# Eight steps written out, and modulation tables read where they stand

### What does this kernel compute?

```python
# layer 0: modulated key projection, per-token attention of 16 heads, modulated output projection
style = s @ aff_w.T + aff_b
w_mod = w[None] * style[:, None, :]
w_mod = w_mod * rsqrt(sum(w_mod * w_mod, axis=2) + EPS)[:, :, None]
kx = einsum('bni,boi->bno', x, w_mod) + b          # q = k = v = kx
A = softmax(einsum('bnhd,bnjd->bnhj', q, k) / sqrt(D))
out = modulated_linear(einsum('bnhj,bnjd->bnhd', A, v))   # o_w
x = x + out
# layer 1: modulated linear, clipped
x = x + clip(modulated(x, weight) * dcoefs + bias, -256, 256)
# layer 2: bottleneck 256 -> 64 -> 256, both weights scaled and shifted per sample
x = x + (relu(x @ w_down[b]) @ w_up[b] + x)
# layer 3: a low-rank layer whose factor U is decoded from the condition
U = (mu @ W_dec + b_dec).reshape(B, 257, 30)
x = x + (x @ (U @ V)[:, :-1] + (U @ V)[:, -1])
```

### What does the change do?

The loop is gone: bodies 2 to 5 are written out like the others, so step numbers are always constants. cur_a, cur_c and um_pad's per-step copies are dropped. GpSimd, ScalarE and VectorE read table_a and table_c at the step's columns. um_all becomes a view of the first 30 of 64 columns of a um_pad that holds all 16 samples, and TensorE reads its factors there. The waits on cur_a_set, cur_c_set and u_done go; each reader waits for the setup once, in its first step. The memset of um_pad covers 3,072 elements a partition, where two memsets covered 384 and 480.

```diff
-            with eng.Fori(0, (STEPS - 4) // 2) as m:
-                body(Step(2 * m + 2, 0, m + 1), "XKPSBC")
-                body(Step(2 * m + 3, 1, m + 1), "XKPSBC")
+            for i in range(2, STEPS - 2):
+                body(Step(i, i % 2, i // 2), "XKPSBC")
...
-        um_pad = sb("um_pad", [P, NB, KC + 1, HID])
+        um_pad = sb("um_pad", [P, B, KC + 1, HID])
+        um_all = um_pad[:, :, :, 0:RANK]
...
             pool.memset(um_pad[:, :, :, :], 0.0).then_inc(pads_done, 1)
-            pool.memset(um_all[:, :, KC, :], 0.0).then_inc(pads_done, 1)
...
-                styles = cur_c[:, c.par, col:col + 4].rearrange("p (k b) -> p b k", b=NB)
+                styles = table_c[:, c.i, col:col + 4].rearrange("p (k b) -> p b k", b=NB)
...
                 if "B" in stages:
-                    pool.wait_ge(cur_c_set, s.i + 1)
+                    if s.i == 0:
+                        pool.wait_ge(su_tab, 7)
                     wait(pool, c1_mm, 2 * s.i)
                     modulate(1, s, 0, wo_done)
...
             def prepare_a(a):
-                wait(dve, keys_ev, 4 * a.i)
-                dve.tensor_copy(cur_a[:, :], table_a[:, a.i, :]).then_inc(cur_a_set, 1)
-                dve.wait_ge(cur_a_set, a.i + 1)
                 wait(dve, k_mm, 2 * a.i)
                 for b in range(NB):
                     for c in range(KC):
                         dve.tensor_scalar(w_mod[0][:, b, c, :], w_t[:, 0, c, :],
-                                          cur_a[:, 2 * c + b:2 * c + b + 1], None, ALU.mult).then_inc(wk_done, 1)
+                                          table_a[:, a.i, 2 * c + b:2 * c + b + 1], None, ALU.mult).then_inc(wk_done, 1)
...
-            def take_matrices(s):
-
-                wait(dve, c5_mm, s.i)
-                dve.tensor_copy(cur_c[:, s.par, 16:17], table_c[:, s.i, 16:17]).then_inc(u_done, 1)
-                dve.tensor_copy(um_pad[:, :, :, 0:RANK], um_all[:, bass.ds(NB * s.i, NB), :, :]).then_inc(u_done, 1)
...
-            def take_columns(s):
-
-                wait(dve, y3_done, s.i - 1)
-                dve.tensor_copy(cur_c[:, s.par, 0:16], table_c[:, s.i, 0:16]).then_inc(cur_c_set, 1)
...
-                pe.wait_ge(u_done, 2 * (c.i + 1))
                 for k in range(KC):
                     for b in range(NB):
-                        mm(rest_banks(c)[HID * b:HID * (b + 1), 0, 0:N], um_pad[:, b, k, :],
+                        mm(rest_banks(c)[HID * b:HID * (b + 1), 0, 0:N], um_pad[:, NB * c.i + b, k, :],
                            x2[:, k, N * b:N * (b + 1)], start=(k == 0), stop=False, skip_group_check=True)
```

More of the change, by code:

```diff
@@ L52, in wait @@
 def wait(eng, sem, count):
-    if isinstance(count, int) and count <= 0:
+    if count <= 0:
         return
     eng.wait_ge(sem, count)
-def held(eng, *values):
-    return [v if isinstance(v, int) else eng.snap(v) for v in values]
 def cond_resid_kernel(nc, x, cond, ka_w, ka_b, k_w, k_b, oa_w, oa_b, o_w, o_b, w1, b1, la_w, la_b,
@@ L106, in cond_resid_kernel @@
         table_c = sb("table_c", [P, STEPS, 17])
-        cur_a = sb("cur_a", [P, 8])
-        cur_c = sb("cur_c", [P, 2, 17])
         w_t = sb("w_t", [P, LAYERS, KC, F])
@@ L112, in cond_resid_kernel @@
         v_rows = sb("v_rows", [P, F])
-        um_all = sb("um_all", [P, B, KC + 1, RANK])
+        um_pad = sb("um_pad", [P, B, KC + 1, HID])
         gcols = sb("gcols", [P, 5 * HID])
@@ L177, in rest_banks @@
         def rest_banks(c):
-            return pa if isinstance(c.i, int) and c.i == STEPS - 1 else pc
+            return pa if c.i == STEPS - 1 else pc
         ld_k = sem("ld_k")
@@ L227, in cond_resid_kernel @@
         su_m_ev = sem("su_m_ev")
-        cur_a_set = sem("cur_a_set")
         wk_done = sem("wk_done")
@@ L251, in cond_resid_kernel @@
         o_ev = sem("o_ev")
-        cur_c_set = sem("cur_c_set")
         wo_done = sem("wo_done")
@@ L257, in cond_resid_kernel @@
         gate_mul = sem("gate_mul")
-        u_done = sem("u_done")
         c1_mm = sem("c1_mm")
@@ L333, in load_gates @@
             def load_gates(s):
-                used, first = held(sp, 2 * s.i, NB * s.i)
-                rows = rows_dram[bass.ds(first, NB), :]
+                used, first = 2 * s.i, NB * s.i
+                rows = rows_dram[first:first + NB, :]
                 wait(sp, gate_mul, used)
@@ L350, in spread @@
             def spread(a):
-                evacuated, read, split, stored = held(sp, 4 * (a.i + 1), CH * (a.i - 1), a.i + 1, 64 * (a.uses + 1))
+                evacuated, read, split, stored = 4 * (a.i + 1), CH * (a.i - 1), a.i + 1, 64 * (a.uses + 1)
                 sp.wait_ge(keys_ev, evacuated)
@@ L358, in store_keys @@
                         .then_inc(st_keys[a.par], 16)
-                start = isinstance(a.i, int) and a.i == 0
+                start = a.i == 0
                 if not start:
@@ L364, in spread @@
                 wait(sp, g_mm, read)
-                if isinstance(a.i, int) and a.i == 1:
+                if a.i == 1:
                     sp.wait_ge(su_u, UCH)
@@ L389, in load_x @@
             def load_x(a):
-                first, used = held(sp, a.i * T, 2 * (a.i - 1))
-                rows = x_rows[bass.ds(first, T), :].rearrange("(q p) f -> p q f", p=P)
+                first, used = a.i * T, 2 * (a.i - 1)
+                rows = x_rows[first:first + T, :].rearrange("(q p) f -> p q f", p=P)
                 wait(sp, xt_mm, used)
@@ L399, in body @@
                     spread(following(s))
-                if isinstance(s.i, int) and s.i == 0:
+                if s.i == 0:
                     decoder_in()
@@ L410, in body @@
                     c = preceding(s)
-                    first, ready = held(sp, c.i * T, 2 * (c.i + 1))
-                    rows = out_rows[bass.ds(first, T), :].rearrange("(q p) f -> p q f", p=P)
+                    first, ready = c.i * T, 2 * (c.i + 1)
+                    rows = out_rows[first:first + T, :].rearrange("(q p) f -> p q f", p=P)
                     sp.wait_ge(out_ev, ready)
@@ L451, in _ @@
             pool.memset(um_pad[:, :, :, :], 0.0).then_inc(pads_done, 1)
-            pool.memset(um_all[:, :, KC, :], 0.0).then_inc(pads_done, 1)
             pool.memset(ones[:, :], 1.0).then_inc(pads_done, 1)
             left, right = (mask[96:98, side, :].rearrange("p (t g) -> p t g", t=2) for side in range(2))
-            pool.wait_ge(pads_done, 7)
+            pool.wait_ge(pads_done, 6)
             pool.memset(left, 1.0).then_inc(mask_base, 1)
@@ L498, in modulate_low_rank @@
                 pool.wait_ge(ld_gate, 32 * (c.i + 1))
-                if isinstance(c.i, int) and c.i == 0:
+                if c.i == 0:
                     pool.wait_ge(ld_up, 16 * NB)
@@ L574, in keys_evacuate @@
             def keys_evacuate(a):
-                if isinstance(a.i, int) and a.i == 0:
+                if a.i == 0:
                     act.wait_ge(ld_bias_k, 16 * 2)
@@ L582, in keys_evacuate @@
                     act.wait_ge(h_done, a.i)
-                act.wait_ge(cur_a_set, a.i + 1)
+                if a.i == 0:
+                    act.wait_ge(su_tab, 2)
                 for c in range(KC):
@@ L588, in keys_evacuate @@
                         act.activation(keys[:, c, t], pa[:, c, t], ACT.Identity, bias=biases[:, 3, c:c + 1],
-                                       scale=cur_a[:, 4 + 2 * c + b:5 + 2 * c + b]).then_inc(keys_ev, 1)
+                                       scale=table_a[:, a.i, 4 + 2 * c + b:5 + 2 * c + b]).then_inc(keys_ev, 1)
             def exponent(s, n):
@@ L599, in spread_diagonal @@
                 wait(act, av_mm, CH * s.i + n - 1)
-                if isinstance(s.i, int) and s.i == 0 and n == 0:
+                if s.i == 0 and n == 0:
                     act.wait_ge(diag_zero, 1)
@@ L613, in evacuate_l1 @@
                     act.activation(y[:, o, t], rest_banks(c)[:, o, t], ACT.Identity, bias=bias1[:, o:o + 1],
-                                   scale=cur_c[:, c.par, k:k + 1]).then_inc(c2_ev, 1)
+                                   scale=table_c[:, c.i, k:k + 1]).then_inc(c2_ev, 1)
             def body(s, stages):
                 c = preceding(s)
-                ends = isinstance(s.i, int) and s.i == STEPS - 1
+                ends = s.i == STEPS - 1
                 if "B" in stages:
@@ L629, in body @@
                 if "C" in stages:
-                    act.wait_ge(cur_c_set, c.i + 1)
+                    if c.i == 0:
+                        act.wait_ge(su_tab, 7)
                     wait(act, x2_done, 2 * c.i)
@@ L649, in body @@
                     wait(act, c6_mm, 2 * c.i)
-                    act.activation(y3[:, :], rest_banks(c)[:, 0, 0:N], ACT.Identity, bias=cur_c[:, c.par, 16:17])\
+                    act.activation(y3[:, :], rest_banks(c)[:, 0, 0:N], ACT.Identity, bias=table_c[:, c.i, 16:17])\
                         .then_inc(y3_done, 1)
@@ L729, in split_high @@
                 dve.wait_ge(keys_ev, 4 * (a.i + 1))
```

(28 more changed lines are left out.)

### Where does the old version spend its time?

The page is one execution under the profiler, slowest core; times in us unless marked ns, Lnnn a source line. Parts: engine busy times, 40 slices in busy tenths (PEclk is TensorE's granted clock), DMA queues, the critical chain, the costliest instruction groups (busy, mean ns, idle before and its releaser), DMA issues.

```text
span 366.4 us, 9655 instructions
## 1 busy us (share of the span) xinstructions
PE 292.9 (80%) x3981; PEld 227.8 (62%) x3981; DVE 254.9 (70%) x388; ACT 196.1 (54%) x278; POOL 136.2 (37%) x134
## 2 busy tenths in 40 slices
PE   4859675476979999989793987999989697869665
PEld 3616564263856886778473865887678466656444
DVE  0234587894999698979885599889988974782130
ACT  2404166514565687569651756496649645772021
POOL 8020313338824262436142453246415441423030
PEclk9989855559999889999895999898999986798899
DMA  5988967977853679478937594379848946001401
GB/s 165 378 202 183 229 138 190 250 126 160 189 151 116 116 206 224 135 171 197 227 94 163 147 226 134 50 193 236 206 68 217 214 128 141 18 2 24 128 6 59
DMA packets 61984, 56.84 MB, mean 155 GB/s; under 512 B 26760, under 2 KB 47160, under 8 KB 61814
## 3 DMA queue, kind: packets, MB, share of 16 engines
q1 hardware_dynamic: 61686, 55.99, 64.0%
q0 software_dynamic: 256, 0.22, 0.2%
HBM read 17.79 MB, written 8.92 MB: 73 GB/s over the span
## 4 chain that ended last, share of the span: by engine, by line
PE 29%; DVE 27%; issue 15%; SPq 13%; DMA 8%; POOL 4%; ACT 3%; DVEq 0%; POOLq 0%; ACTq 0%
PE psum L1075 8%; DMA o_t<-o_rows 6%; SPq L301 6%; PE psum L1029 5%; SPq L406 4%; PE psum L1085 3%; DVE o_rows L784 3%; DVE x L792 3%; DVE row_sum L762 3%; SPq L373 3%; DVE x_res L724 3%; DVE y L799 2%; DVE row_max L752 2%; DMA gram<-part_l 2%; DVE cur_a L712 2%
## 5 line engine op out<-in xcount | busy, mean ns | idle before, releaser
L605 ACT ACTIVATE diag<-z_t 32x512 f32<-32x512 f32 x128 | 96.9, 757 | 29.1 <-DVE z_t L772 26.4
L480 POOL TENSOR_TENSOR z<-z,row_inv 128x512 f32<-128x512 f32 x32 | 34.0, 1066 | 100.2 <-DVE row_inv L765 100.2
L1029 PE MATMUL psum<-gram 98*32 98x32 bf16 x2048 | 59.5, 305 | 9.2 <-DMA gram<-part_l 3.5
L1029 PEld LDWEIGHTS psum<-gram 98*32 98x32 bf16 x2048 | 57.1, 216 | 14.6 <-issue 10.8
L493 POOL TENSOR_TENSOR w_mod<-w_t,cur_c 128x1024 f32<-128x1024 f32 x16 | 31.9, 2013 | 46.9 <-DVE cur_c L823 46.9
L594 ACT ACTIVATE z<-z 128x512 f32<-128x512 f32 x32 | 24.6, 770 | 45.3 <-DVE z L755 45.2
L1045 PE MATMUL psum<-diag,keys_v 128*16 128x128 f32 x1024 | 37.3, 296 | 14.1 <-ACT diag L605 14.1
L1045 PEld LDWEIGHTS psum<-diag,keys_v 128*16 128x16 f32 x1024 | 28.1, 113 | 25.2 <-ACT diag L605 12.0
L1007 PE MATMUL psum<-x_t,w_mod 128*128 128x256 f32 x128 | 38.4, 465 | 5.9 <-issue 5.7
L792 DVE SCALAR_TENSOR_TENSOR x<-psum,cur_c,x_res 128x256 f32<-128x256 f32 x32 | 29.7, 1023 | 18.4 <-PE psum L1075 18.0
L1075 PE MATMUL psum<-o_t,w_mod 128*128 128x256 f32 x128 | 32.4, 410 | 8.1 <-DMA o_t<-o_rows 6.9
(11 more groups left out here) (118 smaller groups left out, 398.1 us busy)
## 6 DMA issues: line engine op xcount, KB each, us to landing
gram<-part_h SPq DMA_DIRECT2D x48, 256.0 KB, 5.4
gram<-part_m SPq DMA_DIRECT2D x32, 256.0 KB, 6.7
x_in<-in_x_dram SPq DMA_DIRECT2D x8, 512.0 KB, 9.1
gram<-part_l SPq DMA_DIRECT2D x16, 256.0 KB, 3.7
keys_dram<-keys SPq DMA_DIRECT2D x32, 128.0 KB, 6.1
keys_v<-keys_dram SPq DMA_DIRECT2D x8, 512.0 KB, 4.3
o_t<-o_rows SPq DMA_DIRECT2D x32, 128.0 KB, 4.1
out_dram<-out_sb SPq DMA_DIRECT2D x8, 512.0 KB, 8.8
```

Of the source, the lines that this page charges most:

```text
L480: pool.tensor_tensor(z[:, b], z[:, b], row_inv[:, b, :].unsqueeze(2).to_broadcast([P, GC, 32]), ALU.mult).then_inc(norm_done, 1)
L605: act.activation(diag[r, b, :, r], z_t[r, b], ACT.Copy).then_inc(diag_done, 1)
L1029: last = mm(psum[32 * q:32 * q + 32, SC + n % 2, 32 * g:32 * g + 32], left[:, :, q * G + grp], right[:, :, q * G + grp], start=True, stop= ...
```

### How fast was the old version?

| what | value |
|---|---|
| median of three executions | 370.45 us (368.34 to 372.09) |
| profiled execution | 368.25 us, span 366.4 us |
| TensorE busy | 292.9 us (80%) |
| VectorE busy | 254.9 us (70%) |
| ScalarE, GpSimd busy | 196.1 us (54%), 136.2 us (37%) |
| GpSimd waiting for cur_c before L493 | 46.9 us in 8 waits |
| TensorE waiting for the x2 add L801 before L1095 | 16.9 us in 8 waits |
| TensorE's idle time before L1075, waiting for o_t | 0.38, 1.39, 0.58 and 1.54 us, at 127, 162, 240 and 275 us of the span |

### Faster or slower?

Change in run time: +2.6%.

The changed kernel took 381.34 us (377.49 to 386.23, four executions), the kernel before 369.51 us in the same comparison: a ratio of 1.0257 with a 95% interval of 1.0191 to 1.0323. It is slower by 2.6%.

A forecast was written before the change was run, and what follows sets the result against it. Each middle step was taken to alternate TensorE's unbroken stretch and VectorE's sequence to the next x2 add. -5.5 - 3.9 + 11 = +1.6 us with full collision, -9 us without, weighed at two thirds: 368.5 us, range 360 to 375.

The forecast's parts named there:

- The jump of the loop: At the loop's jump back TensorE stood 5.71 us before L1007; straight code should save nearly all of it, -5.5 us.
- o_t, the attention outputs that the output projection reads, comes some 3 us earlier: GpSimd starts right after its last normalisation; TensorE's waits for o_t in four steps could go, at most -3.9 us.
- The moved modulation: GpSimd's earlier modulation of 2.0 us meets VectorE's second x2 add, which TensorE awaits; the add loses about 1.7 us.
- Six steps of it: The delay of the second x2 add, about 1.7 us, counted over six steps: +10 us.
- The first step's low split: In the first step the low split meets GpSimd's earlier modulations too: about +1 us.
- The collision: GpSimd's moved modulations meeting the second x2 add: sum +1.6 us if full, -9 us if absent; weighed at about two thirds.
- the same sum: The whole kernel's terms with a full collision: -5.5 - 3.9 + 11 = +1.6 us.
- The strongest slower case: Full collision, with straight code stalling at fetches of its own as the jump did: about 377 us.

### Why was the prediction wrong?

It forecast 368.5 us, within 360 to 375, most likely within 1% of before (0.42, with 0.40 for faster); measured were 381.34 us.

The main cause of the slowdown is an order, not a cost of the new reads. In each of six steps GpSimd's first weight modulation, no longer held back by the copy of the columns, now starts just ahead of VectorE's second x2 add (the sum that closes layer 1), which is held by it: 2.26 us in place of 0.69. TensorE waits for exactly this add before its down projection, and then runs part of its stretch from there to the next output projection, in which it has no wait, at the lower clock. With the loop written out and all copies kept, moving nothing but the copy of the columns, and with it the modulations, took the kernel from 363.64 to 382.26 us. One wait that puts the modulations back brought the changed kernel to 363.68 us; one that only keeps them behind the two adds brought it to 363.43 us.

- *The jump of the loop costs about 5.5 us.* Right in kind, and rather too small: written out alone, the kernel took 363.64 us against 371.74 us (interval of the ratio 0.9703 to 0.9881). The stop of 5.71 us is gone and no other came in its place. The step that held the jump took 43.56 us, 8.75 us more than the mean of the four other middle steps; behind the stop the key projection took 5.68 us, and 3.72 us in straight code. Here too the work behind a stop of TensorE was left out of the price. The Trainium skill says on the page "Runtime: NRT & Kernel Launch", section "Instruction fetch mechanics", that a taken branch to a target outside the fetched pages stalls until the target is fetched; the trace agrees, with 5.71 us on TensorE and issue as the only releaser.
- *o_t, the attention outputs that the output projection reads, comes some 3 us earlier, for at most -3.9 us.* The waits for o_t in the middle steps did vanish (one of 3.02 us in the last steps, which the table of before leaves out, stayed at 2.71), VectorE's pair of instructions for the residual input, x_res, fell from 2.52 to 0.84 us, but nothing came of it: when the modulations ran early and spared the add, the kernel was no faster (363.43 us) than with the modulations late (363.68 us).
- *The moved modulation holds the second add for about 1.7 us, in six steps.* Right: the add took 2.26 or 2.27 us in each of six, 1.58 us more.
- *Six steps of it make +10 us.* This is the step that failed, and its size is what went wrong. It priced the lateness of the add and took TensorE's work behind it as fixed. That work got slower too. With the add delayed 1.54 us by spare work of VectorE, and nothing held, the kernel took 379.93 us where it took 363.43 without the spare work (on another chip), and TensorE's unbroken stretch grew from 18.48 to 20.01 us as its granted clock fell from 0.89 to 0.82. With spare products for TensorE in the wait of the changed kernel, this stretch fell from 20.47 to 17.66 us and its clock rose from 0.80 to 0.94. Between the two written-out kernels with all copies, one with the columns copied early, a middle step grew by 1.88 us on VectorE's side (from the output projection to the next down projection) and by 1.15 us on TensorE's (its work by 1.61 us, 18.33 to 19.94, less the waits for o_t that vanished). In five steps that is 15.1 us; 2.5 us were lost ahead of the first down projection and 0.7 us behind the last of these steps, which makes the 18.3 us between the two profiled executions.
- *The first step's low split (the third bf16 part of the keys) meets the modulations too, about +1 us.* It does, by 0.63 us (1.80 in place of 1.17), but a cost is not seen: it took 1.81 us as well in the kernel whose modulations wait for the two adds, which lost nothing.
- *The collision is full with a chance of two thirds.* The collision was full. The rows before pointed to it more strongly than two thirds: the add took 1.42 us each time it met a normalisation, and GpSimd's list puts the modulation straight behind the last one. Even so, with the full collision the same sum gives 372 us (370.45 + 1.6); of the 9 us that it lacks, the slower stretch of TensorE is the part that the runs show, and the gain of 3.9 us that did not come is another.
- *The strongest slower case was a stall at fetches, 377 us.* The kernel did come out slower, but not in this way: no stop like that of the jump is left in its middle steps.

Not settled: how the loss divides in the whole kernel. The gain of 6.6 us by the medians that spare products in the wait brought (374.73 against 381.34 us) was measured on another chip than the changed kernel, with intervals that meet, and the products outlasted the wait in four of six steps, so the clock's share stands on the stretches. The stretches are read from one profiled execution of each kernel, and that of the changed kernel is its longest; the kernel with its columns copied early, 382.26 us and 19.94 us at a clock of 0.82, shows the same without it.

### What carries over to other kernels?

A short copy that another engine waits for may be what holds that engine's long instruction away from a critical one; before dropping it, place the released instruction on the timeline and see what it will meet there. Price a wait of TensorE twice, for itself and for the work behind it: read the granted clock of that stretch after long and after short waits. When a wait is freed, put back the order that mattered with a wait on the critical result itself, as one line did here.

### What did the runs show of the hardware?

- VectorE's add of two SBUF tiles stands still for about the rest of a GpSimd instruction on SBUF: 0.69 us alone, 1.41 behind part of a normalisation of 1.10 us, 2.26 behind a modulation (the add began at 225.68 us, the modulation ended near 227.4, the add at 227.94). During the second modulation the copy out of PSUM took 1.02 us and the transpose 0.69 us, against 1.06 and 0.65 elsewhere in the step. The Trainium skill, page "Trainium Architecture — The Big Picture", section "What this means for kernel authors", calls the port pair that the two engines share "an exclusive lock (not a bandwidth split)"; the trace agrees for the add.
- GpSimd's instructions are stretched as well: its residue (the keys less their bf16 part) took 2.13 us where it began ahead of VectorE's first adds and 5.33 us where both began at 210.72 us in the changed kernel.
- The granted clock fell in waits of similar length in some steps and not in others: after 3.44 us of waiting the down projection ran in 1.08 us, after 3.27 us in 1.97, both in the kernel before. Delaying the second add by 1.54 us raised the wait before the first five of these stretches from 2.77 to 4.01 us in the mean, and moved their mean clock from 0.89 to 0.82.
- It was also low with no idle time of TensorE in the view, in the scores and the key projection. In the kernel with the modulations behind the adds the mean clock was 0.69 from 226 to 230 us, busy all through, after 1.00 in the 10.6 us before:

```profile
226.00:230.00 4.00, 4.00 (x110) 3.69 (x103) 2.21 (x3) 1.55 (x2) 0.00 (x0) 0.69 0.87 113
```
